# Re-ordered twelve-block transformer kernel: routed weights spread by DMA, an explicit job plan, and a reworked layer 1

## What was changed

- Expert blocks: the weights per token and expert (16 or 8 rows) are turned by TensorE, copied out by ScalarE, stored to a scratch area in DRAM and read back by DMA, broadcast over the partitions. GpSimd multiplies the hidden units by them, where VectorE did it from the third product. The third product is gone. All chunks of a group are kept, so that gates and ups come first (three PSUM banks in turn) and the downs later. The routing is a stream of its own for each engine (letters b, r, c).
- L1x: the mask enters the scores in PSUM by a bf16 product; the score products contract over 64 partitions instead of 128 with zeros; one maximum straight from PSUM, four exponentials with bias and sum in one pass take the place of a mask add, a copy, a maximum, a subtraction, an exponential and a sum.
- L1f: the product with wi is made once for each chunk; the second expert's value is the first one's PSUM with a correction added (pick1 holds minus the first pick and plus the second).
- L2f: the scores are written out in four steps instead of one.
- PLAN lists the groups of each context; a group need not stay in its context, and the two contexts may have different numbers of groups of a block. ORDER is a new string throughout.

```diff
+def sp_keep(nc, j, experts):
+    nc.sync.wait_ge(*j.at("combT", 1))
+    nc.sync.dma_start(j.core.scratch[j.context.number][0:experts, 0:j.tok], j.m["combT"][:]).then_inc(*j.up("kept", 16))
+def sp_spread_64(nc, j, experts, parts):
+    sp_keep(nc, j, experts)
+    held = j.core.scratch[j.context.number][0:experts, 0:j.tok].rearrange("(f r) t -> r f t", r=2)
+    n = experts // 2 // parts
+    for part in range(parts):
+        yield
+        if part == 0:
+            nc.sync.wait_ge(*j.at("kept", 16))
+        f = slice(part * n, (part + 1) * n)
+        for r in range(2):
+            nc.sync.dma_start(j.m["spread"][64 * r:64 * r + 64, f, :],
+                              held[r:r + 1, f, :].to_broadcast([64, n, j.tok])).then_inc(*j.up(f"spread{part}", 16))
+def sp_spread_192(nc, j, experts):
+    sp_keep(nc, j, experts)
+    held = j.core.scratch[j.context.number][0:experts, 0:j.tok]
+    for part in range(experts // 2):
+        yield
+        if part == 0:
+            nc.sync.wait_ge(*j.at("kept", 16))
+        three = j.m["spread"][:, 3 * part:3 * part + 3, :]
+        nc.sync.dma_start(three[:, 0:3:2, :], held[2 * part:2 * part + 2, :].unsqueeze(0).to_broadcast([P, 2, j.tok])).then_inc(
+            *j.up(f"spread{part}", 16))
+        for r in range(2):
+            nc.sync.dma_start(three[64 * r:64 * r + 64, 1, :],
+                              held[2 * part + r:2 * part + r + 1, :].to_broadcast([64, j.tok])).then_inc(*j.up(f"spread{part}", 16))
+def pool_mix(nc, j, n, parts, transfers):
+    for f in range(n):
+        yield
+        if f % (n // parts) == 0:
+            nc.gpsimd.wait_ge(*j.at(f"spread{f // (n // parts)}", 16 * transfers))
+        nc.gpsimd.wait_ge(*j.at("gated", f + 1))
+        h = j.m["h"][:, f, :]
+        nc.gpsimd.tensor_tensor(h, h, j.m["spread"][:, f, :], ALU.mult).then_inc(*j.up("mixed"))
...
-def pe_experts(nc, j, spread, hidden):
+def pe_gates(nc, j, hidden):
     t, m, psum = nc.tensor, j.m, j.psum
-    n = -(-hidden // P)
-    for f in range(n + 1):
-        if f < n:
-            rows = min(P, hidden - f * P)
-            cols = slice(f * P, f * P + rows)
-            yield
-            if f == 0:
-                t.wait_ge(*j.at("combT", 1))
-            else:
-                t.wait_ge(*j.at("silu", f))
-            t.matmul(psum[0:rows, 1, 0:j.tok], j.weight("gate")[:, cols], m["xT"][:], start=True, stop=True).then_inc(*j.up("gate"))
-            yield
-            if f > 0:
-                t.wait_ge(*j.at("gated", f))
-            t.matmul(psum[0:rows, 2, 0:j.tok], j.weight("up")[:, cols], m["xT"][:], start=True, stop=True).then_inc(*j.up("upper"))
-            yield
-            if f > 0:
-                t.wait_ge(*j.at("mixed", f))
-            t.matmul(psum[0:rows, 3, 0:j.tok], spread[:, cols], m["combT"][:], start=True, stop=True).then_inc(*j.up("spread"))
+    for f in range(-(-hidden // P)):
+        rows = min(P, hidden - f * P)
+        cols = slice(f * P, f * P + rows)
+        yield
+        if f > 1:
+            t.wait_ge(*j.at("gated", f - 1))
+        t.matmul(psum[0:rows, 1 + 2 * f % 3, 0:j.tok], j.weight("gate")[:, cols], m["xT"][:], start=True, stop=True).then_inc(*j.up("gate"))
+        yield
         if f > 0:
-            before = f - 1
-            rows = min(P, hidden - before * P)
-            yield
-            t.wait_ge(*j.at("mixed", f))
-            for k in range(j.tiles):
-                put = t.matmul(psum[:, 0, k * P:(k + 1) * P], m["h"][0:rows, before % 2, k * P:(k + 1) * P],
-                               j.weight("down")[0:rows, before * P:(before + 1) * P], start=(before == 0 and k == 0),
-                               stop=(before == n - 1), skip_group_check=True)
-            put.then_inc(*j.up("down"))
...
     t.wait_ge(*j.at("qx", 3))
+    t.wait_ge(*j.at("masked", 1))
+    for h in range(2):
+        t.matmul(psum[:, h, 0:2 * keys].rearrange("p (t k) -> p t k", t=2)[:, :, 0:SC], j.half["ident"], m["mb"][:],
+                 start=True, stop=False, skip_group_check=True)
     for n in range(j.tiles):
-        for h in range(2):
-            for bank, size, kT in ((0, SC, m["kcT"]), (1, S, m["klT"])):
-                for r in range(2):
-                    s = 2 * n + r
-                    put = t.matmul(psum[64 * r:64 * r + 64, bank, (2 * h + n) * size:(2 * h + n + 1) * size],
-                                   m["qT"][:, h, s * S:(s + 1) * S], kT[:, s * size:(s + 1) * size], start=True, stop=True)
+        for first, size, kT in ((n * keys, SC, m["kcT"]), (n * keys + SC, S, m["klT"])):
+            for r in range(2):
+                s = 2 * n + r
+                for h in range(2):
+                    f = slice(64 * h, 64 * h + 64)
+                    put = t.matmul(psum[64 * r:64 * r + 64, h, first:first + size], m["qT"][f, s * S:(s + 1) * S],
+                                   kT[f, s * size:(s + 1) * size], start=False, stop=True, skip_group_check=True)
     put.then_inc(*j.up("scores"))
...
-    s.wait_ge(*j.at("scores", 1))
-    prob = m["p"][:].rearrange("p h t k -> p (h t) k")
-    s.copy(prob[:, :, SC:keys], psum[:, 1, 0:4 * S].rearrange("p (n k) -> p n k", k=S)).then_inc(*j.up("va"))
-    yield
-    s.wait_ge(*j.at("low", 1))
-    s.activation(prob, prob, ACT.Exp, scale=64 ** -0.5).then_inc(*j.up("exp"))
+    s.wait_ge(*j.at("max", 2))
+    for h in range(2):
+        for n in range(2):
+            put = s.activation(m["p"][:, h, n, :], psum[:, h, n * keys:(n + 1) * keys], ACT.Exp, bias=m["nm"][:, 2 * h + n:2 * h + n + 1],
+                               scale=64 ** -0.5, accum_out=m["z"][:, 2 * h + n:2 * h + n + 1])
+    put.then_inc(*j.up("exp"))
...
-    v.wait_ge(*j.at("masked", 1))
-    v.tensor_tensor(m["p"][:, :, :, 0:SC], psum[:, 0, :].rearrange("p (h t k) -> p h t k", h=2, t=2), bcast(m["mb"][:], 1, 2),
-                    ALU.add).then_inc(*j.up("resid"))
-    yield
-    v.wait_ge(*j.at("va", 1))
-    v.wait_ge(*j.at("resid", 1))
-    v.tensor_reduce(m["mx"][:], prob, AX, ALU.max).then_inc(*j.up("max"))
+    v.tensor_reduce(m["mx"][:].rearrange("p (h t) -> p h t", h=2),
+                    psum[:, 0:2, 0:2 * keys].rearrange("p h (t k) -> p h t k", t=2), AX, ALU.max).then_inc(*j.up("max"))
     yield
     v.wait_ge(*j.at("max", 1))
-    v.tensor_tensor(prob, prob, bcast(m["mx"][:], 2, keys), ALU.subtract).then_inc(*j.up("low"))
+    v.tensor_scalar(m["nm"][:], m["mx"][:], -(64 ** -0.5), None, ALU.mult).then_inc(*j.up("max"))
     yield
     v.wait_ge(*j.at("exp", 1))
-    v.tensor_reduce(m["mx"][:], prob, AX, ALU.add).then_inc(*j.up("sums"))
+    v.reciprocal(m["z"][:], m["z"][:]).then_inc(*j.up("sums"))
     yield
     v.wait_ge(*j.at("sums", 2))
-    v.reciprocal(m["mx"][:], m["mx"][:]).then_inc(*j.up("sums"))
-    yield
-    v.wait_ge(*j.at("sums", 3))
-    v.tensor_tensor(prob, prob, bcast(m["mx"][:], 2, keys), ALU.mult).then_inc(*j.up("y"))
+    v.tensor_tensor(prob, prob, bcast(m["z"][:], 2, keys), ALU.mult).then_inc(*j.up("mixed"))
...
-    for f in range(4):
-        cols = slice(f * P, (f + 1) * P)
-        for r in range(2):
-            n = 2 * f + r
-            bank = 1 + n % 3
-            yield
-            if n == 0:
-                t.wait_ge(*j.at("low", 2))
-            if n >= 3:
-                t.wait_ge(*j.at("silu" if (n - 3) % 2 == 0 else "gated", (n - 3) // 2 + 1))
+    for f, r in ((0, 0), (1, 0), (0, 1), (2, 0), (1, 1), (3, 0), (2, 1), (3, 1)):
+        cols, bank = slice(f * P, (f + 1) * P), 1 + f % 3
+        yield
+        if r == 0:
+            if f < 3:
+                t.wait_ge(*j.at("low", max(f, 1)))
+            else:
+                t.wait_ge(*j.at("gated", f - 2))
             t.matmul(psum[:, bank, :], j.weight("wi")[:, cols], m["xT"][:], start=True, stop=False)
-            t.matmul(psum[:, bank, :], j.weight("lb")[:, cols], m["low"][:, r, :], start=False, stop=True).then_inc(*j.up("inner"))
+            t.matmul(psum[:, bank, :], j.weight("lb")[:, cols], m["low"][:, 0, :], start=False, stop=True).then_inc(*j.up("inner"))
+        else:
+            t.wait_ge(*j.at("silu", f + 1))
+            t.wait_ge(*j.at("low", 2))
+            t.matmul(psum[:, bank, :], j.weight("lb")[:, cols], m["low"][:, 1, :], start=False, stop=True,
+                     skip_group_check=True).then_inc(*j.up("gate"))
...
     for u in range(2):
         for n in range(4):
+            if n % 2 == 0:
+                yield
+            if u == 0 and n == 0:
+                t.wait_ge(*j.at("k_ready", 1))
+                t.wait_ge(*j.at("q_ready", 2))
             for q_, k_, last in ((m["qnT"], m["knT"][:, n, :], False), (m["qrT"], m["krT"][:], True)):
...
+PLAN = (
+    "a1a0a7a6b0b2b1b6c2c0c6c3d5d2ddd7d6d4d9dee0e1e2e6f0f2f6f4g0g4g2g6h0h2h6h4i2i8i6i1iciai0j2j0j4j6k0k6k2k4l0l2l4l7l3",
+    "a2a4a3a5b3b4b7b5c1c5c4c7d1d3d0dad8dcdbdfe5e4e3e7f3f1f5f7g1g3g5g7h1h7h3h5i4i3i5i9i7ieidibifj1j5j3j7k3k1k5k7l1l5l6")
 ORDER = (
```

(64 more changed lines are left out.)

431 lines of the change are left out of this document (201 added, 230 removed).

## The computation

```python
# layer 3's feed-forward (x: 4096 tokens x 128); layers 0 and 2 have the same form
comb = jnp.zeros((N, E), x.dtype).at[jnp.arange(N)[:, None], topk_idx].add(topk_w)
for e in range(E):
    g = xf @ wg[e].T
    u = xf @ wu[e].T
    y = jax.nn.silu(g) * u @ w_down[e].T
    out = out + comb[:, e:e + 1] * y
shared = jax.nn.silu(xf @ sg_gate.T) * (xf @ sg_up.T) @ sg_down.T
x = x + (shared + out)
```

## Baseline

| what | us |
|---|---|
| time of 3 runs: median (lowest to highest) | 3172.81 (3168.29 to 3181.76) |
| the profiled execution's own time | 3161.48 |
| its span in the trace | 3160.1 |
| TensorE (PE) busy | 2623.2 (83%) |
| VectorE (DVE) busy | 2062.0 (65%) |
| ScalarE (ACT) busy | 1138.0 (36%) |
| GpSimd (POOL) busy | 480.7 (15%) |
| mean granted TensorE clock, share of full | 0.897 |

### One profiled run, no edit

How to read it: one execution, slowest core, us unless ns; L and a number is a source line. 1 busy time by engine, 2 the same in 40 slices (tenths; PEclk the granted TensorE clock), 3 DMA queues, 4 the chain that set the end, 5 groups by cost and what they waited for, 6 DMA issues and landing times.

```text
span 3160.1 us, 65795 instructions
## 1 busy us (share of the span) xinstructions
PE 2623.2 (83%) x28350; PEld 1803.7 (57%) x28400; DVE 2062.0 (65%) x5468; ACT 1138.0 (36%) x1680; POOL 480.7 (15%) x420
## 2 busy tenths in 40 slices
PE   5787898777888997777888888888888888779999
PEld 3464556665555554444666666666555555556665
DVE  5777887777545567888755555555655446665655
ACT  2343223443433225555322332332344454522222
POOL 3220003443111320000111111111000013320000
PEclk8798999777888998999988888888899988979999
DMA  3000000000000001000000000000100000000000
GB/s 118 7 1 6 1 6 25 15 13 9 2 2 5 1 16 42 12 6 2 9 14 2 2 2 2 2 2 12 45 12 12 2 1 1 1 1 8 7 7 7
DMA packets 17573, 34.70 MB, mean 11 GB/s; under 512 B 5633, under 2 KB 12417, under 8 KB 16897
## 3 DMA queue, kind: packets, MB, share of 16 engines
q1 hardware_dynamic: 17280, 30.48, 3.2%
HBM read 28.38 MB, written 2.10 MB: 10 GB/s over the span
## 4 chain that ended last, share of the span: by engine, by line
PE 36%; DVE 9%; issue 2%; ACT 2%; POOL 1%; DVEq 0%; ACTq 0%
PE psum L792 5%; PE psum L777 4%; PE psum L781 4%; PE psum L1964 3%; DVE c_L3x_top L1515 2%; PE psum L405 2%; PE psum L1983 2%; PE psum L1399 1%; PE psum L1409 1%; PE psum L2277 1%; PE psum L785 1%; PE psum L1990 1%; DVE c_L2f_y L2177 1%; PE psum L2015 1%; PE psum L1422 1%
## 5 line engine op out<-in xcount | busy, mean ns | idle before, releaser
L819 DVE TENSOR_TENSOR c_L3f_h<-c_L3f_h,psum 128x512 f32<-128x512 f32 (+1 forms) x112 | 76.9, 687 | 118.3 <-PE psum L781 118.3
L807 ACT ACTIVATE c_L3f_h<-psum 128x512 f32<-128x512 f32 (+1 forms) x112 | 66.9, 597 | 237.3 <-PE psum L777 237.2
L792 PEld LDWEIGHTS psum<-weights,c_L3f_h 128*128 128x128 f32 (+1 forms) x896 | 116.3, 191 | 34.6 <-issue 29.6
L792 PE MATMUL psum<-weights,c_L3f_h 128*128 128x128 f32 (+1 forms) x896 | 119.3, 276 | 1.5 <-DVE c_L3f_h L823 0.5
L777 PE MATMUL psum<-c_L3f_xT,weights 128*128 128x512 f32 (+1 forms) x224 | 116.9, 604 | 1.6 <-ACT c_L3f_combT L742 1.3
L781 PE MATMUL psum<-c_L3f_xT,weights 128*128 128x512 f32 (+1 forms) x224 | 115.3, 596 | 0.0
L1515 DVE TENSOR_REDUCE c_L3x_top<-psum 128x16 f32<-128x2048 f32 x32 | 73.4, 2292 | 54.1 <-PE psum L1399 54.1
L1727 PE MATMUL psum<-constants_held,c_L2x_p 128*128 128x128 f32 x512 | 81.4, 313 | 29.8 <-ACT c_L2x_p L1760 29.8
L1727 PEld LDWEIGHTS psum<-constants_held,c_L2x_p 128*128 128x128 f32 x512 | 67.6, 162 | 61.4 <-ACT c_L2x_p L1760 53.5
L1964 PE MATMUL psum<-c_L2f_xT,weights 128*128 128x256 f32 x384 | 100.3, 425 | 0.1
L1760 ACT ACTIVATE c_L2x_p<-c_L2x_p 128x1024 f32<-128x1024 f32 x64 | 67.7, 1057 | 83.4 <-DVE c_L2x_p L1795 81.8
(11 more groups left out here) (637 smaller groups left out, 7079.5 us busy)
## 6 DMA issues: line engine op xcount, KB each, us to landing
c_L0x_ctxT<-ctxT SPq DMA_DIRECT2D x8, 384.0 KB, 8.1
c_L1x_ctx<-ctx SPq DMA_DIRECT2D x16, 192.0 KB, 2.4
c_L2x_ctxT<-ctxT SPq DMA_DIRECT2D x8, 384.0 KB, 3.6
c_L3x_ctxT<-ctxT SPq DMA_DIRECT2D x8, 384.0 KB, 3.6
weights<-weights SPq DMA_DIRECT2D x1, 2628.0 KB, 10.2
weights<-weights SPq DMA_DIRECT2D x1, 2345.0 KB, 9.3
out<-x_held SPq DMA_DIRECT2D x8, 256.0 KB, 2.3
weights<-weights SPq DMA_DIRECT2D x1, 1552.0 KB, 11.5
```

Of the source, the lines that this page charges most:

```text
L792: put = t.matmul(psum[:, 0, k * P:(k + 1) * P], m["h"][0:rows, before % 2, k * P:(k + 1) * P], j.weight("down")[0:rows, before * P:(before ...
L807: s.activation(m["h"][0:rows, f % 2, :], j.psum[0:rows, 1, 0:j.tok], ACT.Silu).then_inc(*j.up("silu"))
L819: v.tensor_tensor(h, h, j.psum[0:rows, 2, 0:j.tok], ALU.mult).then_inc(*j.up("gated"))
```

## Measured

The edit saved 4.9% of the run time.

The changed kernel took 3011.32 us (median of 4 runs, 3001.72 to 3041.88), against 3170.55 us of the kernel before in the same comparison (4 runs, 3167.86 to 3181.76): a ratio of 0.9508, 95% interval 0.9436 to 0.958. The same kernel on another chip took 2998.80 us against 3172.37 us, ratio 0.9455 (0.9427 to 0.9483).

What follows compares the result with a forecast made beforehand. TensorE was taken to bound the kernel, 2623 of 3160 us busy. From 3173 us: minus 127 removed products, plus 15 added, minus 30 L1x, minus 70 order, plus 10 at the end, giving 2971 us, between 2880 and 3065.

Steps and rivals of the forecast that it cites:

- The removed products: TensorE in L3f, L0f, L2f and L1f: spread products and half of the wi products go, together 127 us saved.
- the 42 us: L3f: 112 spread products at 0.38 us taken from TensorE, to show nearly whole because the engine is never free there.
- the wi products of L1f: L1f: half of the wi products go, 64 instructions at 0.60 us, 38 us at the most, taken as 35 us.
- The added products: TensorE: float32 turns of the expert weights, and mask products in L1x, add about 15 us.
- L1x, priced at 30 us: L1x: four wide VectorE passes fewer per group; TensorE had waited 42.5 us for the last one; 30 us saved.
- The work handed from VectorE to GpSimd: L3f, L0f and L2f: 224 multiplications go to GpSimd, said to have room everywhere; no size given.
- The order: Whole kernel: groups changing context let VectorE-heavy blocks overlap TensorE-heavy ones across block borders; 70 us saved of 537 us idle.
- The 10 us lost at the end: Kernel's end: gates no longer overlap their own downs, weights go through DRAM, last downs run alone; 10 us lost.
- the rival at 3200 us: Expert groups: DRAM trip and slower GpSimd cost TensorE 10 us in each of 32; about 3200 us; unlikely, slower 0.05.

## Looking back

### Why the prediction came out in the right range, and which of its terms were wrong

The time before was 3171 us; 2971 us (2880 to 3065) was forecast and 3011 us measured. No one cause made the gain. On one chip the changed kernel was 174 us faster, and that splits into four parts of similar size and a small rest: L2f's score burst written in four steps, 52 us (what the changed kernel lost when the burst was put back whole); the second multiplication of the hidden units taken from VectorE, about 41 us (what it lost with a dummy multiplication in its place); the rework of layer 1, 40 us (what the kernel before gained with it alone, in its old order); 256 spread products taken from TensorE, 32 us (what the changed kernel lost with 256 like them). The 41 us were measured on another chip, and each of these prices but layer 1's has an error of 11 to 15 us. With the burst, the second multiplication, the 256 products and the feed-forward half of layer 1 undone together the changed kernel took 3133 us where the kernel before took 3178. So the parts add up within their errors, and what is left for the new order, the plan and the expert weights' way by DMA and GpSimd is about 15 us.

1. **The removed products, priced at 127 us, brought about 48. This step failed.** The price was the mean duration of a product, 0.38 us for a bf16 one of 512 columns. The timeline of the kernel before shows the next product starting 0.22 us after it; the rest of its duration overlaps. In L3f, where the 42 us were to show nearly whole, TensorE's time with its idle time fell from 344.5 to 319.6 us: 25 us for 112 products, 0.22 us each. All 256 together were worth 32 us, as some of them stood beside idle time. The same holds for the wi products of L1f: the mean duration of 64 instructions was taken as saved, 35 us. With layer 1's rework alone L1f's busy time fell by 24 us and 9 us came back as idle time, which leaves 16. The start-to-start distance stands in the timeline of the kernel before.
   The added products, priced at 15 us, cost less than nothing in TensorE's listed time. The turns of the expert weights (16.3 us) and the mask products (6.5 us) stand against turns of 12.0 us that the kernel before made for the spread products, and L1x's score products, which now contract over 64 partitions, fell from 41.3 to 22.7 us (24.5 with the rework alone).

2. **L1x, priced at 30 us by TensorE's wait of 42.5 us for its last VectorE pass: the size is right, and the mechanism in the old order.** With the rework of layer 1 alone in the kernel before, that wait fell to 12.0 us, the wait behind it rose from 24.5 to 35.2 us, and L1x's part of TensorE's time fell from 273 to 244 us. In the changed kernel the same wait is still 29.1 us, and L1x's 25 us are nearly all busy time (197 to 176 us), part of it clock: TensorE was busy there at half clock for 82 us before and for 43 us after. Three wide VectorE passes a group went, not four: the mask add (0.69 us), the subtraction (1.68 us) and the sum (0.95 us).

3. **The work handed from VectorE to GpSimd got no number. This step was left out.** In L0f VectorE was busy for 82% to 84% of the time beside a TensorE at 90% to 92%, so that it was a second limit there, not spare. In the kernel before (PE, PEld, DVE, ACT, POOL busy, PE clock, DMA share, GB/s):

```profile
300.00:400.00 100.00, 90.09 (x416) 54.13 (x421) 81.96 (x304) 31.84 (x47) 4.00 (x4) 0.98 0.00 1
400.00:500.00 100.00, 91.79 (x424) 55.48 (x432) 84.36 (x296) 28.27 (x44) 10.27 (x9) 1.00 0.03 8
```

   A dummy VectorE multiplication of each chunk, put into the changed kernel, cost about 41 us (29 to 45). GpSimd takes 1.28 to 1.30 us for what VectorE does in 0.69, and has the time. But its work makes other VectorE passes longer. Two passes of L0f's routing (count: shortest/median/longest ns, first and last start), in the kernel before and in the changed one:

```profile
L932 DVE TENSOR_TENSOR c_L0f_choice<-c_L0f_choice,c_L0f_gmask x8: 216/218/226, 264.2 to 462.4; 128x64 f32<-128x64 f32 x8
L935 DVE TENSOR_SCALAR c_L0f_gmask<-c_L0f_gmask x8: 184/187/194, 264.5 to 463.2; 128x64 f32<-128x64 f32 x8
```

```profile
L965 DVE TENSOR_TENSOR c_L0f_choice<-c_L0f_choice,c_L0f_gmask x8: 218/1220/1224, 280.2 to 492.0; 128x64 f32<-128x64 f32 x8
L968 DVE TENSOR_SCALAR c_L0f_gmask<-c_L0f_gmask x8: 195/1155/1162, 280.5 to 492.3; 128x64 f32<-128x64 f32 x8
```

   The timeline of the changed kernel shows them beside GpSimd's multiplications, and TensorE behind them:

```profile
302.95 7.38 POOL L781 TENSOR_TENSOR c_L0f_h<-c_L0f_h,c_L0f_spread 128x512 f32<-128x512 f32 x6 [0.40 <-DMA c_L0f_spread<-scratch]
...
305.52 1.22 DVE L965 TENSOR_TENSOR c_L0f_choice<-c_L0f_choice,c_L0f_gmask 128x64 f32<-128x64 f32 x1
...
306.78 1.16 DVE L968 TENSOR_SCALAR c_L0f_gmask<-c_L0f_gmask 128x64 f32<-128x64 f32 x1
307.97 1.22 DVE L971 TENSOR_TENSOR c_L0f_choice<-c_L0f_choice,c_L0f_gmask 128x64 f32<-128x64 f32 x1
...
309.35 1.27 DVE L816 TENSOR_TENSOR c_L0f_h<-c_L0f_h,psum 128x512 f32<-128x512 f32 x2
...
310.08 2.08 PE L793 MATMUL psum<-c_L0f_xT,weights 128*128 128x512 f32 x2 [3.21 <-DVE c_L0f_h L816]
```

   In this trace 130 short VectorE passes took over 0.4 us longer than their like in the kernel before, and every one of them ended 0.02 to 0.09 us after a GpSimd instruction had ended. All VectorE's passes that were over 0.15 us longer make up 139 us of added time, where the kernel before has 33 us. In L0f it is 47 us, which is more than the 44 us of multiplications that VectorE was relieved of there: its busy time in that block went only from 211 to 206 us. So the 41 us are what a VectorE pass costs while GpSimd multiplies. What the handover was worth with this side effect was not measured; the effect is inside the 15 us that are left for the order, the plan and the weights' new way.

4. **The order, priced at 70 us for overlap across block borders: the size is near, the mechanism is another.** L1x and L2x, the stretches that were to gain, are still at 71% to 75% of TensorE; L2x and L2a together gave 6 us. A gain of 52 us came from the four steps inside L2f. There a burst of 256 small TensorE products per group had been outrunning the fetch of instructions, as far as the trace shows it: holes of up to 2.4 us, each ending 1.2 to 1.6 us after a 16384-byte instruction packet has landed, 34 us of them before, 20 us after and 38 us with the burst put back whole. With the burst put back whole L2f lost 46 us, and the holes are 19 of them; the rest is 13 us more waiting for VectorE and 15 us more busy time, at half clock. In the old order four steps, half of them with other work in between, gained only 7 us. By these two runs the 52 us belong to the steps together with an order that takes them up. The line in the diff that splits the burst was read and given no weight, though the row of L2f's score products in the trace of before had 35 us of idle time with no releaser.
   L3a is the block where overlap across borders does show. It has the same instructions, and fell from 236 to 194 us, with its idle time halved; but L3x, which now runs beside it, took 18 us more. The two together fell by 24 us (558 to 534), with 93 and 92 us of their busy time at half clock. In the kernel with four parts undone they are only 4 us below the kernel before (554 us), but with 140 us at half clock.

5. **The 10 us lost at the end, and the rival at 3200 us (the weights' way through DRAM): neither came.** TensorE waited 7 us in all for GpSimd, while GpSimd waited 238 us for the spread weights, off the path. The last group's down products run alone, but without a hole. TensorE's timeline at the end of the changed kernel:

```profile
2982.16 1.02 PE L797 MATMUL psum<-c_L3f_xT,weights 128*64 128x512 f32 x2
2983.11 14.24 PE L826 MATMUL psum<-weights,c_L3f_h 128*128 128x128 f32 x120
```

   120 instructions in 14.24 us are 0.12 us each, as elsewhere. They had to be done at some time.

So 79 us too much for removed products, 15 us for added ones that cost nothing, nothing for VectorE's 41 us, and a size that happened to fit for the order (70 us against 52 and about 15): the errors partly cancelled, which was luck, and the sum was 40 us low.

L0f lost 64 products and half of its VectorE passes on hidden units, and its TensorE time did not fall (238 us before, 235 and 247 us in two traces after). Two things took the gain back. Its gate products wait 23 to 25 us for VectorE's product with the up half, where the up products had waited 9 us before, and VectorE was late there at least in part by the stretched passes, as the timeline of point 3 shows at 310 us. And TensorE was busy at half clock for 20 and 46 us where it had been 9 us. In L0f the second trace had 25 us more at half clock and 11 us more busy time, so that each us at half clock costs 0.43; by that estimate the clock took back 5 and 16 us, and without it L0f's busy time would have fallen by 12 us in both traces, near 64 x 0.22 = 14 us. What gates ahead of downs in three banks do to this was not tried.

Left open: TensorE's time at half clock was 549 us before and 418 to 435 us after. At 0.42 us for each us, the rate of L3x's two traces, this is an estimated 48 to 55 us of the gain. It is no fifth part: with layer 1's rework alone the time at half clock stayed at 550 us, with the burst whole it was 470 us where the changed kernel on that chip had 418 (22 us of that price, by the same estimate), with the extra products 455 us (15 us). What moves the clock was not separated. The kernel before also split the expert weights into three bf16 parts for the spread products, by 160 small VectorE passes of 30 us in all; they went too, and no run prices them.

### What to carry to other kernels

Price a removed matmul by the distance to the next start in a dense stretch of the timeline, not by its mean duration. Look at idle time with no releaser inside bursts of very small instructions: if it ends a fixed time after an instruction packet, put longer work in between, and let the order take up the new steps, or, as here in the old order, the consumer of the burst waits instead. An engine at 80% beside one at 90% is a second limit, so moving its work to an idle engine gets a number of its own, and so does what the other engine's new work does to the passes that stay behind.

### What the runs showed of the hardware that was not expected

- A burst of float32 products over 32 partitions and 64 columns starts an instruction every 0.01 us or so, and had 52 holes of 0.65 to 2.4 us in three traces, each ending 1.2 to 1.6 us after a packet of 16384 bytes landed, 2.2 to 2.9 us after it set out.
- The time at half clock differs between profiles of one kernel by block: L3x was busy for 315 us in one trace of the changed kernel and 297 us in another, with 96 and 52 us of that at half clock. A difference of 20 us between single traces of such a block says nothing by itself.
- While GpSimd multiplied the hidden units by the spread weights, VectorE's short elementwise passes and copies between tiles in on-chip memory waited for it. All 89 that began in the middle of such a multiplication were stretched (0.19 to 0.22 us became 1.16 to 1.22 us in the rows of L0f). None of 36 reductions, reciprocals and normalisation statistics was.
- VectorE's products of 512 columns that read PSUM were not slowed by it: 683 ns for the 58 in L0f and L3f that ran beside a multiplication by the spread weights, 685 ns for the others, in stretches where a quarter to a third of the DMA engines' time went to transfers (72 to 101 GB/s).
